# Token tail of a ViT tower: attention of the next chunk in the slots of the expert pairs, gate copies on ScalarE

**Profile.** One profiled execution on the slowest core, in us unless ns is written; L12 is line 12 of the kernel. 1 busy time (PEld: TensorE's weight loads), 2 busy tenths in 40 slices (PEclk: granted clock), 3 DMA queues, 4 the chain that ended last, 5 costly groups with the idle time before them and its releaser, 6 DMA issues. The chain is left out here.

```text
span 1890.3 us, 99197 instructions
## 1 busy us (share of the span) xinstructions
PE 1661.3 (88%) x44176; PEld 977.6 (52%) x44176; DVE 1112.3 (59%) x1907; ACT 692.8 (37%) x903; POOL 90.8 (5%) x76
## 2 busy tenths in 40 slices
PE   8789999988999999889999989999999477777777
PEld 6756666666455555645555564343333253535453
DVE  5357777764677777477777743333333345464645
ACT  2223333322333333223333325555555234343434
POOL 0000000000000000000000000000000103030304
PEclk9899999999999999999999999999999668686859
DMA  6145656543788888278888725555554200000000
GB/s 225 19 124 165 171 164 169 165 138 94 245 276 272 275 271 259 65 242 275 275 278 279 256 67 124 122 122 120 118 119 108 63 1 12 0 11 0 6 0 6
DMA packets 132988, 269.36 MB, mean 142 GB/s; under 512 B 30365, under 2 KB 81118, under 8 KB 132766
## 3 DMA queue, kind: packets, MB, share of 16 engines
q1 hardware_dynamic: 95254, 154.87, 32.6%
q10 hardware_dynamic: 37640, 113.18, 16.1%
HBM read 138.99 MB, written 102.76 MB: 128 GB/s over the span
## 5 line engine op out<-in xcount | busy, mean ns | idle before, releaser
L520 ACT ACTIVATE b_buf<-ps 128x1024 f32<-128x1024 f32 x256 | 261.7, 1022 | 636.1 <-PE ps L401 616.3
L635 DVE STREAM_TRANSPOSE u_sb<-ps 128x1024 f32<-128x1024 f32 x256 | 312.3, 1220 | 152.1 <-PE ps L364 152.1
L653 DVE STREAM_TRANSPOSE y_sb<-ps 128x512 f32<-128x512 f32 x378 | 248.3, 695 | 226.3 <-PE ps L416 226.3
L401 PEld LDWEIGHTS ps<-consts,u_sb 64*64 64x64 f32 x16384 | 272.2, 136 | 124.1 <-issue 124.1
L401 PE MATMUL ps<-consts,u_sb 64*64 64x64 f32 x16384 | 298.3, 222 | 11.5 <-DVE u_sb L635 6.9
L643 DVE STREAM_TRANSPOSE x_turned_g<-b_buf 128x512 f32<-128x512 f32 x384 | 242.2, 670 | 0.0
L390 PE MATMUL ps<-x_in,conv_sb 64*64 64x512 f32 x1536 | 208.2, 609 | 34.5 <-ACT b_buf L520 20.8
L364 PE MATMUL ps<-tt,consts 64*64 64x256 f32 (+1 forms) x2048 | 215.7, 442 | 9.7 <-DMA tt<-mixed 9.6
L416 PE MATMUL ps<-x_turned_g,consts 32*64 32x256 f32 x6144 | 218.7, 388 | 5.3 <-issue 3.6
L416 PEld LDWEIGHTS ps<-x_turned_g,consts 32*64 32x64 f32 x6144 | 115.9, 131 | 128.5 <-issue 110.5
L426 PEld LDWEIGHTS ps<-consts,y_sb 128*32 128x32 f32 x7560 | 88.5, 112 | 118.1 <-DVE y_sb L653 110.4
(11 more groups left out here) (145 smaller groups left out, 1354.7 us busy)
## 6 DMA issues: line engine op xcount, KB each, us to landing
x_pixels<-b_buf ACTq DMA_DIRECT2D x192, 512.0 KB
x_in<-x_pixels SPq DMA_DIRECT2D x192, 512.0 KB, 5.4
mixw<-in_mix_w SPq DMA_DIRECT2D x150, 128.0 KB
tt<-mixed SPq DMA_DIRECT2D x512, 30.0 KB
mixw<-in_mix_w ACTq DMA_DIRECT2D x10, 640.0 KB
tt<-mixed SPq DMA_DIRECT2D x268, 20.0 KB
tt<-mixed ACTq DMA_DIRECT2D x244, 20.0 KB
x_in<-in_x_cols SPq DMA_DIRECT2D x64, 64.0 KB, 2.0
```

The source lines that it names most:

```text
L401: last = mm(x_ps[x * 64:(x + 1) * 64, y, t * 64:(t + 1) * 64], u_sb[y * 64:(y + 1) * 64, t * 128 + x * 64:t * 128 + (x + 1) * 64], inv_h[y ...
L520: act.activation(b_buf[u][:, :], x_f, ACT.Gelu).then_inc(act_b, 1)
L635: dve.transpose(u_sb[:, :].rearrange("p (x o b) -> p o x b", o=C, b=2), u_ps.rearrange("p k (n o q) -> p o (k n) q", o=C, q=4)).then_inc(d ...
L653: last = dve.transpose(y_to[:, :].rearrange("p (k c q) -> p c k q", c=C, q=4)[:, n * 16:(n + 1) * 16], ps[:, banks + 4 * n:banks + 2 + 4 * ...
```

**Starting point.**

| | us |
|---|---|
| median of three runs | 1892.93 |
| profiled execution, own time | 1892.08 |
| its span | 1890.3 |
| TensorE busy (88%) | 1661.3 |
| VectorE busy (59%) | 1112.3 |
| ScalarE busy (37%) | 692.8 |
| GpSimd busy (5%) | 90.8 |

**Computes.**

```python
# h: [64 images, 64 tokens, 64], from the spectral tower
h = h + attention(layernorm(h))          # one head, softmax over the 64 tokens of an image, D = 64
x = layernorm(h)
logits = x @ gate_w + gate_b             # 16 experts
w, idx = top_k(logits, 2);  w = softmax(w)
hid = relu(x @ w1[e] + b1[e])            # every expert, F = 128
moe = sum over the two best e of w_e * (hid @ w2[e] + b2[e])
h = h + layernorm(x + moe) * gamma + beta
```

**Patch.** The hardware loops of the tail are written out. The attention code is cut into 15 stages (0 to 14). Chunk 0 runs its stages alone; after that each engine, in expert pair p of chunk c (p from 1 to 15), also executes stage p-1 of chunk c+1. The third layer norm and the store of chunk c-1 run in pairs 2 and 3 of chunk c (`turn_z`, `end_sums`, `end_root`, `end_tokens`). The first two expert steps of chunk c+1 are issued in the last pair of chunk c. PSUM is divided: banks 0, 1 for `up` (three before), 2 for `spread` (two before), 3, 4 for `down`, and 5, 6, 7 for all of attention, with waits for their copies. `tok_h2`, `tok_n2`, `x_hl`, `gate_t` and `z_sb` become pairs of buffers, and the third norm gets its own statistics and scratch. `keep_spread` moves from VectorE (`tensor_copy`) to ScalarE (`activation Copy`).

```diff
-        UP_BANK, GATE_BANK, DOWN_BANK = (0, 1, 6), (2, 3), (4, 5)
+        UP_BANK, GATE_BANK, DOWN_BANK = (0, 1), 2, (3, 4)
...
 # TensorE
-            with pe.Fori(0, TOK // CH) as c:
...
-                up(0)
-                up(1)
...
-                up(2)
-                spread(0)
-                for p in range(PAIRS):
-                    if 2 * p + 3 < steps:
-                        up(2 * p + 3)
-                    if p + 1 < PAIRS:
-                        spread(p + 1)
-                    down(p)
-                    if 2 * p + 4 < steps:
-                        up(2 * p + 4)
...
+            def attention_stage(n, at):
+                if at == 0:
+                    reorder(n)
+                elif at == 2:
+                    turn_tokens(n)
+                elif at == 3:
+                    project(n)
+                elif at == 4:
+                    scores(n)
+                elif at == 6:
+                    turn_probabilities(n)
+                elif at == 7:
+                    mix_values(n)
+                elif at == 8:
+                    project_out(n)
+                elif at == 10:
+                    turn_normed(n)
+                elif at == 11:
+                    gate_scores(n)
+                elif at == 13:
+                    turn_gates(n)
+                elif at == 14:
+                    bias_sums(n)
...
+            for c in range(CHUNKS):
                 for p in range(PAIRS):
-                    if 2 * p + 3 < steps:
-                        up(2 * p + 3)
                     if p + 1 < PAIRS:
...
+                        up(c, 2 * p + 2)
+                    elif c + 1 < CHUNKS:
+                        up(c + 1, 0)
+                    if p + 1 < PAIRS:
+                        spread(c, p + 1)
+                    elif c + 1 < CHUNKS:
+                        spread(c + 1, 0)
+                    down(c, p)
+                    if p == LAG - 1 and c >= 1:
+                        turn_z(c - 1)
+                    if c + 1 < CHUNKS and p >= 1:
+                        attention_stage(c + 1, p - 1)
+                    if p + 1 < PAIRS:
+                        up(c, 2 * p + 3)
+                    elif c + 1 < CHUNKS:
+                        up(c + 1, 1)
+            turn_z(CHUNKS - 1)
 # ScalarE
+            def keep_spread(c, p):
+                act.wait_ge(spread_done, c * PAIRS + p + 1)
+                if c * PAIRS + p >= 3:
+                    act.wait_ge(weighed_done, c * PAIRS + p - 2)
+                act.activation(spread_g[(c * PAIRS + p) % 3][:, :], bank[:, GATE_BANK, :], ACT.Copy).then_inc(spread_kept, 1)
...
+            for c in range(CHUNKS):
+                for p in range(PAIRS):
+                    if p == LAG and c >= 1:
+                        end_root(c - 1)
+                    if p + 1 < PAIRS:
+                        rectify(c, 2 * p + 2)
...
+                    if p + 1 < PAIRS:
+                        keep_spread(c, p + 1)
...
+                    if c + 1 < CHUNKS and p >= 1:
+                        attention_stage(c + 1, p - 1)
+                    if p + 1 < PAIRS:
+                        rectify(c, 2 * p + 3)
...
 # VectorE
-                keep_spread(0)
                 for p in range(PAIRS):
-                    if p + 1 < PAIRS:
-                        keep_spread(p + 1)
-                    weigh(p)
+                    weigh(c, p)
+                    if p == LAG - 1 and c >= 1:
+                        end_sums(c - 1)
+                    if p == LAG and c >= 1:
+                        end_tokens(c - 1)
+                    if c + 1 < CHUNKS and p >= 1:
+                        attention_stage(c + 1, p - 1)
+            end_sums(CHUNKS - 1)
+            end_tokens(CHUNKS - 1)
```

More of the change, by code:

```diff
@@ L745, in attention_and_experts @@
         weighed = [sb(f"weighed{u}", [128, HALF]) for u in range(2)]
-        z_sb = sb("z_sb", [128, CH])
+        z_sb = [sb(f"z_sb_{u}", [128, CH]) for u in range(2)]
         acc1 = sb("acc1", [128, CT, D])
@@ L812, in store @@
                 for s in range(2):
[L813 to L822, removed]
+                    sp.wait_ge(e_dve[s], END_STEPS * (c + 1))
+                sp.dma_start(out_rows[c:c + 1].rearrange("c p t w -> p (c t) w"), tok_o[:, :, :]).then_inc(st_out, 16)
+            for c in range(CHUNKS):
+                if c + 1 < CHUNKS:
+                    for s in range(2):
+                        sp.wait_ge(t_pe[s], c * STEPS["pe"] + 1)
+                    load(c + 1)
+                if c >= 1:
+                    store(c - 1)
+            store(CHUNKS - 1)
+            sp.wait_ge(st_out, 1 + 16 * CHUNKS)
         @block.gpsimd
@@ new lines, in tok, with act_past, dve_past, reorder @@
+            def tok(t):
+                return slice(t * 128, (t + 1) * 128)
+            def act_past(s, n, k):
+                pe.wait_ge(t_act[s], n * STEPS["act"] + k)
+            def dve_past(s, n, name):
+                pe.wait_ge(t_dve[s], n * STEPS["dve"] + PLACE[name])
+            def reorder(n):
+                pe.wait_ge(ld_tok, n * 16 + 16)
+                for s in range(2):
+                    if n >= 1:
+                        if s == 0:
+                            act_past(0, n - 1, 11)
+                        else:
+                            pe.wait_ge(z_kept[1], n)
@@ L867, in _, with turn_z @@
                     for t in TILES[s]:
-                        last = mm(bank[:, 4 + s, t % HT * D:(t % HT + 1) * D], h_in[:, tok(t)], order[:, :],
+                        last = mm(bank[:, 5 + s, t % HT * D:(t % HT + 1) * D], h_in[:, tok(t)], order[:, :],
                                   start=True, stop=True, skip_group_check=True)
                     last.then_inc(t_pe[s], 1)
+            def turn_z(c):
+                pe.wait_ge(added, (c + 1) * PAIRS)
                 for s in range(2):
-                    when(t_dve[s], PLACE["n1"], nd)
+                    if c + 2 < CHUNKS:
+                        if s == 0:
+                            pe.wait_ge(z_kept[0], c + 2)
+                        else:
+                            act_past(0, c + 2, 1)
+                    elif c + 2 == CHUNKS:
+                        if s == 0:
+                            pe.wait_ge(z_kept[0], CHUNKS)
+                        else:
+                            act_past(0, CHUNKS - 1, 11)
+                    else:
+                        pe.wait_ge(e_dve[s], c * END_STEPS)
+                    for t in TILES[s]:
+                        last = pe.transpose(bank[:, (7, 5)[s], cols(t)], z_sb[c % 2][:, tok(t)], ident[:, :])
+                    last.then_inc(z_turned[s], 1)
@@ L874, in _, with turn_tokens @@
+            def turn_tokens(n):
+                for s in range(2):
+                    dve_past(s, n, "n1")
+                    if s == 0:
+                        act_past(1, n, 1)
+                    elif n >= 2:
+                        pe.wait_ge(e_dve[0], (n - 2) * END_STEPS + 2)
+                    elif n == 1:
+                        pe.wait_ge(z_kept[0], 1)
                     pe.sem_inc(tail_passed, 1)
                     for t in TILES[s]:
-                        last = pe.transpose(bank[0:D, s, cols(t)], tok_n[:, t, :], ident[:, :])
+                        last = pe.transpose(bank[0:D, 6 + s, cols(t)], tok_n[:, t, :], ident[:, :])
@@ L899, in _ @@
                 for s in range(2):
-                    when(t_dve[s], PLACE["p"], nd)
+                    dve_past(s, n, "p")
+                    if s == 0:
+                        act_past(1, n, 5)
+                    else:
+                        dve_past(0, n, "sub")
                     for t in TILES[s]:
-                        last = pe.transpose(bank[:, 2 + s, cols(t)], prob_bd[:, t, :], ident[:, :])
+                        last = pe.transpose(bank[:, (7, 5)[s], cols(t)], prob_bd[:, t, :], ident[:, :])
@@ L903, in _, with mix_values @@
                     last.then_inc(t_pe[s], 1)
+            def mix_values(n):
                 for s in range(2):
-                    when(t_act[s], 7, na)
+                    act_past(s, n, 7)
+                    if s == 0:
+                        dve_past(1, n, "sub")
+                    else:
+                        act_past(0, n, 7)
                     for t in TILES[s]:
-                        last = mm(bank[0:D, 4 + s, cols(t)], v_sb[:, t, 0:D], prob_t[:, t, :],
+                        last = mm(bank[0:D, 6 + s, cols(t)], v_sb[:, t, 0:D], prob_t[:, t, :],
@@ L946, in spread @@
[L946 to L965, removed]
@@ new lines, in spread, with down @@
+            def spread(c, p):
+                half, e = p * 2 // E, p * 2 % E
+                if c + p >= 1:
+                    pe.wait_ge(spread_kept, c * PAIRS + p)
+                if p == 0 or p * 2 == E:
+                    act_past(half, c, 11)
+                mm(bank[:, GATE_BANK, :], sel[:, e // 2, :], gate_t[c % 2][:, COLS[half]],
```

(237 more changed lines are left out.)

288 lines of the change are left out of this document (112 added, 176 removed).

**Effect.** Faster: a run takes 3.9% less time than it did.

The changed kernel takes 1815.39 us (median of 4 runs, 1811.94 to 1817.80), the kernel before 1888.84 us beside it. The ratio is 0.9606, with a 95% interval of 0.9565 to 0.9647. The profiled execution took 1813.91 us, its span is 1812.0 us.

The account below looks back on a forecast made before the run. Attention was taken as bound by handovers between engines, experts and merged chunks by TensorE. A merged chunk takes 61 us plus 7 of waits, 68; three save 3 x (97.4 - 68) = 88 us, giving 1805 us, range 1780 to 1835.

Parts of the forecast that it names:

- TensorE needs 61 us in a merged chunk and 7 us of waits are added, 68 in all: Merged chunk: TensorE work of 42 + 19 us stays the bound; in-order engines add an estimated 7 us, giving 68 us.
- 42 for the experts and 19 for attention: Merged chunk's TensorE work: 42 us of expert pairs; attention 17 us at the higher clock plus some 2 us outside that window.
- The waits lie mostly in pairs 2 and 3, where the third norm stands: Merged chunk: of an estimated 7 us of waits per chunk, most fall in expert pairs 2 and 3.
- The third norm's place costs something: Pairs 2 and 3: the third norm on VectorE is longer than a 2.4 us pair, within 7 us of waits per chunk.
- VectorE has 43 us of work in a merged chunk, ScalarE 51: Per merged chunk: VectorE 54 us less 16 copies of 0.69 us; ScalarE 41 us plus 16 copies at 0.60 us.
- Three merged chunks save 88 us: Tail: each of three merged chunks takes 68 us in place of 97.4, saving 88 us in all.
- The last chunk costs hardly anything more: Last chunk: the copy's move and the lost PSUM banks cost hardly anything, as ScalarE has room there; no size given.
- It is slower if the clock stays at 0.53: Merged chunks: in-order waits break up TensorE's work, giving 111 us a chunk, 1934 us in all; slower had chance 0.02.

**Why the prediction of 1805 us came out 10 us low, and what made the kernel faster.**

The main cause of the measured outcome, 1888.8 to 1815.4 us, is the overlap of the next chunk's attention with the expert pairs. With all of the change kept but the overlap, the kernel took 1896.2 us against 1894.6 of the kernel before: the rest of the change nets to nothing. In it, the third norm leaves the serial stretch between two chunks, which falls from some 62.5 to 54 us, and the 16 pairs behind it grow from 34.0 to 42.1 us. The copy's move alone gave 1893.7 us.

The overlap gives two things, which the prediction named both. One is the clock. Alone, attention ran at a granted clock of 0.55, which is mostly the lower level of 1.2 GHz; in a merged chunk (16 expert pairs with the next chunk's attention between them) the granted clock is 0.93 to 0.95, mostly 2.4 GHz. When unneeded matmuls filled TensorE's long waits in the kernel without overlap, that kernel fell from 1896.2 us (1894.6 for the kernel before beside it) to 1857.0 us (1889.9 beside it), its tail, which is all behind the spectral layers, from 412.2 to 378.8 us. So 33.4 of the 75.8 us between the tails without and with overlap are to be had with a busy TensorE alone; the other 42.4 us come only with expert work in the place of waits. The Trainium skill, "TensorE: Matmul & The Clock Gate", Part 1, says that the default state is throttled and that activity releases the throttle; by that rule, the traces agree: 0.55 without and 0.92 with filler in the same stages.

Point by point:

- *TensorE needs 61 us in a merged chunk and 7 us of waits are added, 68 in all.* The size was nearly right. From first pair to first pair TensorE is busy 59.9, 60.7 and 62.3 us and idle 7.4, 9.4 and 9.1 us, so the chunks take 67.3, 70.1 and 71.3 us. The first, which has no third norm, is right to 1 us; the other two are 2 and 3 us longer. The split of the 61 us into 42 for the experts and 19 for attention is off: in the kernel before the 16 pairs take 34 us, and the 8 us ahead of them, from the gates to the first pair, belong to attention. The sum does not suffer from it.
- *The waits lie mostly in pairs 2 and 3, where the third norm stands.* This step failed. Of the 9.4 us in which TensorE is idle in merged chunk 1, 2.8 lie there; 1.5, 1.9 and 1.9 us lie behind the `weigh` of pairs 6, 10 and 13, where the attention's exponentials and roots stand, and just as much lies there in merged chunk 0, which has no third norm. With the third norm later, 7.2 us of the 9.4 remained. In these pairs ScalarE first loads a table for its function (1.28 us), and a relu that TensorE needs stands behind the load; then TensorE waits for a long stage of VectorE, as the prediction had it for the norms and the probabilities. Pair 10 of merged chunk 1:

```profile
1661.12 1.28 ACT L1118 ACT_TABLE_LOAD   x1
...
1662.41 0.30 ACT L1118 ACTIVATE stat<-stat 128x4 f32<-128x4 f32 x2
...
1662.62 1.25 ACT L1174 ACTIVATE relu<-bank,b_sb 128x512 f32<-128x512 f32 x2
...
1663.34 1.08 PE L1054 MATMUL bank<-relu,w_sb 128*64 128x512 f32 x4 [0.81 <-ACT relu L1174]
...
1665.50 1.09 PE L990 MATMUL bank<-ident,n_hl 128*128 128x128 f32 x8 [1.08 <-DVE n_hl L1341]
```

- *The third norm's place costs something.* Right: with its sums behind the first norm on VectorE, and its root and end one pair later, the tail shrank by 11.8 us with the same work, in merged chunk 1 by 2.2 us of TensorE's waits and 2.8 us of its busy time at a higher granted clock. The cause is not VectorE's load. ScalarE waits for the root ahead of a relu that could run (3.04 us), and TensorE waits for the normed tokens (`tok_n`), which on VectorE stand behind sums that only that root needs (2.69 us); the two were undone together. With some 10 us more work for VectorE in each merged chunk (the copies of the widened gates put back on it) the tail grew by only 5.0 us. The Trainium skill, "PSUM — Partial Sum Buffer", section "Engine vs sequencer instructions", says that the queues of ScalarE, VectorE and GpSimd are strict FIFO; this is what these rows show.
- *VectorE has 43 us of work in a merged chunk, ScalarE 51.* VectorE was busy 35.7, 43.0 and 42.9 us, as forecast where the third norm is in it. ScalarE was busy only 42.5 to 43.0 us. The forecast had taken 41 us from windows longer than a chunk, which holds 38.3 to 38.5 us of its work, and a merged chunk has four table loads of 1.28 us where a chunk had six; the rest of the difference stays open. The bound is not touched.
- *Three merged chunks save 88 us.* They saved 81.3 us (290.0 less 208.7). The forecast took the longest of the three steps, 97.4 us, for all, where the mean is 96.7; this is 2.2 us of the miss; the rest is that the merged chunks took 208.7 us where 3 x 68 = 204 had been put.
- *The last chunk costs hardly anything more.* This step failed. Its pairs took 42.2 us in place of 34.0. The sum had put a third norm into each of three merged chunks, but merged chunk 0 has none, and that of chunk 2 falls into pairs 2 and 3 of the last chunk, where the gaps between `weigh` grow from 2.52 to 4.83 and 4.60 us: 4.4 us. Each remaining pair takes 2.52 us in place of 2.37, some 2 us in all. The last pair had ended 0.9 us behind its neighbour and now ends 2.5 us behind it, as its second hidden step was no longer made early: 1.6 us. With the third norm later the chunk took 39.4 us.
- *It is slower if the clock stays at 0.53.* It did not; the granted clock of the merged chunks is 0.93 to 0.95.

The two misses, 6.7 us in the merged chunks and 8.2 in the last, with under 1 us at either end, make the tail 73.8 us shorter where 88 had been forecast; the medians differ by 73.5. That the time came out only 10 us above the forecast, though the saving fell 14.5 us short, is luck: the forecast subtracted from 1892.9 us, and with a fourth run beside the changed kernel the median of the kernel before was 1888.8.

**What to carry to other kernels.**

When serial stages full of handovers are merged with dense TensorE work, count two gains: the waits that are filled, and the stages' own matmuls at the higher clock, which here was over a third of the whole and could be had with filler alone. Then look for in-order waits at the seams: work that nobody waits for (a root, sums) must not stand ahead of work that someone does. Moving it by one pair took 11.8 us off the tail here, while 10 us more work a chunk on VectorE added 5.0. Where a relu for TensorE shares ScalarE with roots and exponentials, count the table loads ahead of it too. Work moved off one stretch of a chunk must be priced in every stretch in which it lands, the last included.

**What the runs showed of the hardware.**

The granted clock fell in a stretch in which TensorE had no idle time. In the changed kernel the projections of merged chunk 0 (operands of 64 and 65 partitions, 1560 to 1566 us) are busy throughout, and the expert matmuls behind them run at 0.50:

```profile
1560.00:1566.00 6.00, 6.00 (x27) 2.84 (x23) 2.15 (x5) 2.08 (x5) 1.26 (x1) 0.97 0.01 3
1566.00:1569.00 3.00, 3.00 (x10) 2.06 (x11) 0.50 (x5) 1.65 (x3) 0.00 (x0) 0.50 0.00 0
```

In the kernel with the third norm later, the same stage in merged chunk 1 was followed by no such fall, while in its merged chunk 0 it was (0.59 in the pair behind the stage):

```profile
1639.00:1645.00 6.00, 6.00 (x24) 2.56 (x24) 3.41 (x10) 2.89 (x7) 2.53 (x2) 1.00 0.00 0
1645.00:1650.00 5.00, 4.91 (x52) 3.34 (x52) 4.37 (x18) 2.28 (x5) 0.00 (x0) 1.00 0.02 3
```

What decides it stays open. Such a fall cost about 1 us: the expert work of the pair behind the projections took 3.6 us (1566.34 to 1569.92), that of the pair ahead of them 2.5 us (1557.95 to 1560.41).
